# Decoder layer with experts: key/value products in split precision, a narrow-weight router, split weight loads and a new order of work

### What does this kernel compute?

```python
x = x + rglru(layernorm(x))      # xr,y = x W_xy; conv of 4 taps; two sigmoid gates; scan over 64 steps; gelu(y)*h @ W_resid
x = x + attention(layernorm(x))  # per sequence of 64: keys/values from a context of 64 and from x itself
x = x + experts(layernorm(x))

def attention(x):                # ctx: the context of the sequence
    k = concat(ctx, x @ wk.T); v = concat(ctx, x @ wv.T)
    return softmax((x @ wq.T) @ k.T / 16) @ v @ wo.T

def experts(x):                  # E = 8 experts, F = 256
    inh = sigmoid(x @ Wr / temperature)          # logits: 8 per token
    w = golden_weights(inh)                      # exp(-|inh-1/e|/0.1) in a zone, else the two best; normalized
    h = silu(x @ Wg[e]) * (x @ Wu[e])
    return sum_e w[e] * (h @ Wd[e])
```

### Which lines change?

- New keys and values: `x2t` and the folded weights `qk`, `vo` are kept as `hi` and `lo` parts, and `k_new` and `v_new` use `split_product`. ScalarE rounds (`round_t2`), and VectorE subtracts (`rest_of_t2` per block, `rest_of_fold` twice in all). Scores still read the float32 `x2t`.
- Router: the weights, padded to 32 columns, are now the stationary operand, and each tile writes 32 rows of the result; ScalarE copies it (`take_logits`), and one transpose per block turns it back.
- Early expert steps: the down product goes to the last two banks of `pF`, so that the first half of the next gate/up waits only for the hidden products before it, and the second half for the accumulation.
- Expert weights come in two transfers (gate and up; down), each with its own rounding on ScalarE. The transfers of `w1` and `w_r` move from ScalarE's queue to SyncE's.
- Buffers are shared to make room (`gelu_y` with `tnh`; `x2t_hi`, `x2t_lo` with others), with the waits for it.
- The written order of all engines is changed, above all through the first twenty steps.

```diff
             def k_new(b, n):
                 if b == 0:
                     pe.wait_ge(s_ctx_taken, FOLDED)
-                pe.wait_ge(t_taken[1].sem, t_taken[1].at(b, C))
-                product(pS[n][:, 0:WIDTH[b]], lambda k: qk[:, k, chunk(n)],
-                        lambda k: x2t[:, k, 0:WIDTH[b]], knew_done.sem)
+                    pe.wait_ge(s_fold_lo, 2)
+                w = WIDTH[b]
+                pe.wait_ge(t_taken[1].sem, t_taken[1].at(b, n + 1))
+                pe.wait_ge(t2_lo.sem, t2_lo.at(b, C))
+                split_product(pS[n][:, 0:w], lambda k: qk_hi[:, k, chunk(n)], lambda k: qk_lo[:, k, chunk(n)],
+                              lambda k: x2t_hi[:, k, 0:w], lambda k: x2t_lo[:, k, 0:w], knew_done.sem)
...
                 for t in range(2 * n, 2 * n + 2):
-                    product(pS[1][:, D * (t % 2):D * (t % 2) + D], lambda k: x2t[:, k, chunk(t)],
-                            lambda k: vo[:, k, :], vnew_done.sem if t % 2 else None)
+                    split_product(pS[1][:, D * (t % 2):D * (t % 2) + D], lambda k: x2t_hi[:, k, chunk(t)],
+                                  lambda k: x2t_lo[:, k, chunk(t)], lambda k: vo_hi[:, k, :], lambda k: vo_lo[:, k, :],
+                                  vnew_done.sem if t % 2 else None)
...
             def router(b):
-                for t in range(TILES[b]):
-                    product(pS[0][:, E * t:E * t + E], lambda k: x3t[:, k, chunk(t)], lambda k: w_r[:, k, :],
-                            router_done.sem if t == TILES[b] - 1 else None)
+                for k in range(C):
+                    for t in range(TILES[b]):
+                        last = pe.matmul(pS[0][LOGIT * t:LOGIT * t + LOGIT, 0:P], w_r[:, k, :], x3t[:, k, chunk(t)],
+                                         start=(k == 0), stop=(k == C - 1))
+                last.then_inc(router_done.sem, 1)
+
+            def logits_transpose(b):
+                rows = LOGIT * TILES[b]
+                pe.wait_ge(logits_taken.sem, logits_taken.at(b, 1))
+                pe.transpose(pS[0][:, P:P + rows], logits[0:rows, :], ident[0:rows, 0:rows]).then_inc(logits_done.sem, 1)
...
             def half_of_gate_up(n, u):
-                elif PARTS[n] == 2 and PARTS[n - 1] == 2:
-                    pe.wait_ge(hraw_done.sem, hraw_done.at(n - 1, u + 1))
-                    if u == 0 and n <= EARLY:
-                        pe.wait_ge(acc_done.sem, acc_done.all(n - 1))
-                else:
+                elif PARTS[n] == 1 or u == 0:
+                    pe.wait_ge(hraw_done.sem, hraw_done.at(n - 1, 1))
+                elif n > EARLY:
                     pe.wait_ge(hraw_done.sem, hraw_done.all(n - 1))
-                    if n <= EARLY and (PARTS[n - 1] == 2 or (PARTS[n] == 2 and u == 1)):
-                        pe.wait_ge(acc_done.sem, acc_done.all(n - 1))
...
         def down_bank(n, half):
-            return pF[half] if PARTS[n] == 2 else pF[2]
+            return pF[2 + half]
...
+            def round_t2(b, c):        # ScalarE
+                act.activation(x2t_hi[:, c, 0:w], pS[c][:, 0:w], ACT.Copy).then_inc(t2_hi.sem, 1)
+            def take_logits(b):        # ScalarE
+                act.activation(logits[0:rows, :], pS[0][0:rows, 0:P], ACT.Copy).then_inc(logits_taken.sem, 1)
+            def rest_of_t2(b, c):      # VectorE
+                dve.tensor_tensor(x2t_lo[:, c, 0:w], pS[c][:, 0:w], x2t_hi[:, c, 0:w].bitcast(F32), ALU.subtract)\
+                    .then_inc(t2_lo.sem, 1)
+            def rest_of_fold(n):       # VectorE
+                dve.tensor_tensor((qk_lo, vo_lo)[n][:], bank_of("f", 0, n)[:].rearrange("p (k d) -> p k d", k=C),
+                                  (qk_hi, vo_hi)[n][:].bitcast(F32), ALU.subtract).then_inc(s_fold_lo, 1)
```

More of the change, by code:

```diff
@@ L337, in _ @@
             load_context(5)
[L338 to L341, removed]
+            for c in range(2):
+                load_expert(2, c)
+            for c in range(2):
+                load_expert(3, c)
+            for c in range(2):
+                load_expert(4, c)
+            for c in range(2):
+                load_expert(5, c)
             load_context(6)
             load_context(7)
[L344 to L351, removed]
+            for c in range(2):
+                load_expert(6, c)
+            for c in range(2):
+                load_expert(7, c)
+            for c in range(2):
+                load_expert(8, c)
+            for c in range(2):
+                load_expert(9, c)
+            for c in range(2):
+                load_expert(10, c)
+            for c in range(2):
+                load_expert(11, c)
+            for c in range(2):
+                load_expert(12, c)
+            for c in range(2):
+                load_expert(13, c)
             for blk in range(NB):
@@ L446, in _ @@
                 round_x3(1, c)
-            rest_of_h(3, 0)
             for c in range(2):
                 rest_of_x3(1, c)
+            for c in range(2):
+                expert_lo(4, c)
+            rest_of_h(3, 0)
             inverse_deviation(1, 2)
+            inverse_deviation(0, 4)
             for c in range(2):
                 rest_of_h(4, c)
+            rest_of_h(5, 0)
+            expert_lo(4, 2)
             for c in range(2):
-                expert_lo(4, c)
-            expert_lo(4, 2)
-            rest_of_h(5, 0)
+                expert_lo(5, c)
             for c in range(2):
@@ L460, in _ @@
             for c in range(2):
-                rest_of_h(6, c)
-            for c in range(2):
                 round_x3(2, c)
@@ L465, in _ @@
                 rest_of_x3(2, c)
+            for c in range(2):
+                rest_of_h(6, c)
             inverse_deviation(1, 3)
@@ L475, in _ @@
             rest_of_h(8, 0)
+            for c in range(2):
+                round_x3(3, c)
+            for c in range(2):
+                rest_of_x3(3, c)
             rest_of_h(9, 0)
@@ L478, in _ @@
             rest_of_h(9, 1)
-            for c in range(2):
-                expert_lo(6, c)
+            expert_lo(6, 1)
             expert_lo(6, 2)
@@ L506, in _ @@
                 rest_of_h(17, c)
-            for c in range(2):
-                expert_lo(8, c)
             rest_of_h(18, 0)
-            expert_lo(8, 2)
+            expert_lo(8, 1)
             rest_of_h(18, 1)
@@ L516, in _ @@
                 rest_of_h(21, c)
-            rest_of_h(22, 0)
+            for c in range(2):
+                rest_of_h(22, c)
+            for c in range(2):
+                rest_of_h(23, c)
             for c in range(2):
                 expert_lo(9, c)
-            rest_of_h(22, 1)
-            for c in range(2):
-                rest_of_h(23, c)
             expert_lo(9, 2)
@@ L528, in _ @@
                 rest_of_h(26, c)
+            rest_of_h(27, 0)
             expert_lo(10, 0)
-            for c in range(2):
-                rest_of_h(27, c)
+            rest_of_h(27, 1)
             expert_lo(10, 1)
-            expert_lo(10, 2)
             rest_of_h(28, 0)
@@ L536, in _ @@
                 rest_of_h(29, c)
+            expert_lo(10, 2)
+            for c in range(2):
+                expert_lo(11, c)
+            expert_lo(11, 2)
             for c in range(2):
@@ L547, in _ @@
             for c in range(2):
-                rest_of_h(34, c)
-            for c in range(2):
                 expert_lo(12, c)
             expert_lo(12, 2)
+            for c in range(2):
+                rest_of_h(34, c)
             rest_of_h(35, 0)
@@ L723, in _ @@
             softplus_exp()
-            round_w_xy(0)
+            for c in range(2):
+                round_w_xy(c)
             for c in range(2):
                 take_t1(0, c)
-            round_w_xy(1)
             for c in range(2):
@@ L775, in _ @@
                 square(1, c)
-            for c in range(2):
-                root(1, c)
-            gelu(1, 0)
+            take_vctx(1, 1)
+            take_kctx(2, 0)
+            root(1, 0)
+            take_kctx(2, 1)
             for c in range(2):
                 take_t3(0, c)
+            root(1, 1)
+            gelu(1, 0)
+            take_logits(0)
             for c in range(2):
-                take_kctx(2, c)
-            take_kctx(3, 0)
+                take_kctx(3, c)
             route_tanh(0)
-            gelu(1, 1)
-            take_kctx(3, 1)
             for c in range(2):
                 take_kctx(4, c)
+            gelu(1, 1)
             route_exponentials(0)
@@ L793, in _ @@
                 take_t1(2, c)
-            expert_hi(2)
+            silu(1, 0)
+            expert_hi(2, 0)
+            take_xr(2, 0)
             for c in range(2):
[L796 to L801, removed]
+                round_t2(1, c)
+            take_t2(1, 0)
+            take_xr(2, 1)
+            take_t2(1, 1)
             silu(2, 0)
+            round_h(1, 0)
             for c in range(2):
                 sigmoid(2, 0, c)
-            round_h(1, 0)
+            take_knew(1, 0)
```

(248 more changed lines are left out.)

362 lines of the change are left out of this document (204 added, 158 removed).

### What does the profiler show before the change?

The page is one execution under the profiler, slowest core; times in us unless marked ns, Lnnn a source line. Parts: engine busy times, 40 slices in busy tenths (PEclk is TensorE's granted clock), DMA queues, the critical chain, the costliest instruction groups (busy, mean ns, idle before and its releaser), DMA issues.

```text
span 436.7 us, 6915 instructions
## 1 busy us (share of the span) xinstructions
PE 419.3 (96%) x2544; PEld 356.7 (82%) x2544; DVE 256.8 (59%) x648; ACT 238.5 (55%) x375; POOL 176.9 (41%) x161
## 2 busy tenths in 40 slices
PE   2999999999999989999999999999999999999996
PEld 1876579678868779788898899898898998989886
DVE  4687788849696578957659547343333332443333
ACT  3787993697567984769465534432422423323421
POOL 1231533254505316241652752642452354354552
PEclk9999999999999999999999999999999999999999
DMA  7714031022003000010020100020020010020602
GB/s 260 270 50 121 0 103 44 2 72 74 2 1 110 12 24 2 2 36 38 1 74 2 72 2 0 2 72 2 0 74 0 2 74 0 2 73 2 193 2 72
DMA packets 9649, 21.16 MB, mean 48 GB/s; under 512 B 1040, under 2 KB 5904, under 8 KB 9616
## 3 DMA queue, kind: packets, MB, share of 16 engines
q1 hardware_dynamic: 9040, 20.19, 13.6%
q10 hardware_dynamic: 576, 0.54, 0.4%
HBM read 18.63 MB, written 2.10 MB: 47 GB/s over the span
## 4 chain that ended last, share of the span: by engine, by line
PE 61%; ACT 2%; DVE 1%; issue 1%; POOLq 0%; DVEq 0%
PE bank L1049 54%; PE bank L1041 5%; PE bank L1062 1%; PE bank L1183 1%; PE bank L1201 1%; PE bank L1100 0%; ACT vs L654 0%; POOLq L114 0%; ACT L601 0%; ACT L615 0%; DVE sig L1568 0%; ACT tnh L620 0%; ACT mult L629 0%; DVE sig L1575 0%; ACT L634 0%
## 5 line engine op out<-in xcount | busy, mean ns | idle before, releaser
L1049 PE MATMUL bank<-x3t_parts,w_hi 128*128 128x512 f32 (+1 forms) x640 | 167.6, 351 | 0.6 <-ACT keys L645 0.6
L401 POOL TENSOR_TENSOR h_lo<-h_raw,h_hi 128x512 fp32r<-128x512 f32 x64 | 82.2, 1295 | 165.7 <-ACT h_hi L713 156.3
L1049 PEld LDWEIGHTS bank<-x3t_parts,w_hi 128*128 128x128 f32 x640 | 110.3, 189 | 16.5 <-issue 2.7
L1049 PE MATMUL bank<-x3t_parts,w_lo 128*128 128x512 f32 (+1 forms) x320 | 111.1, 347 | 0.0
L1685 DVE TENSOR_TENSOR h_raw<-bank,h_raw 128x512 f32<-128x512 f32 x64 | 43.7, 689 | 95.7 <-ACT h_raw L709 78.1
L709 ACT ACTIVATE h_raw<-bank 128x512 f32<-128x512 f32 x64 | 37.7, 598 | 94.7 <-PE bank L1049 94.6
L1049 PE MATMUL bank<-w_hi,h_hi 128*128 128x256 f32 x256 | 73.9, 289 | 0.1
L1696 DVE SCALAR_TENSOR_TENSOR x_all<-bank,combine,x_all 128x256 f32<-128x256 f32 x128 | 55.4, 478 | 31.5 <-PE bank L1049 31.3
L1049 PE MATMUL bank<-w_lo,h_hi 128*128 128x256 f32 x256 | 71.5, 279 | 0.0
L1049 PE MATMUL bank<-w_hi,h_lo 128*128 128x256 f32 x256 | 71.5, 279 | 0.0
L1049 PEld LDWEIGHTS bank<-x3t_parts,w_lo 128*128 128x128 f32 x320 | 60.5, 189 | 7.7
(11 more groups left out here) (130 smaller groups left out, 581.2 us busy)
## 6 DMA issues: line engine op xcount, KB each, us to landing
w_raw<-w_experts SPq DMA_DIRECT2D x14, 768.0 KB, 4.3
out<-x_all SPq DMA_DIRECT2D x8, 256.0 KB, 5.3
x_all<-x SPq DMA_DIRECT2D x1, 1792.0 KB, 12.1
ctx_in<-ctx_t SPq DMA_DIRECT2D x3, 512.0 KB, 5.4
h_raw<-ctx_t SPq DMA_DIRECT2D x2, 512.0 KB, 8.7
ctx_in<-ctx_t SPq DMA_DIRECT2D x3, 256.0 KB, 3.1
w_raw<-w_xy SPq DMA_DIRECT2D x2, 256.0 KB, 5.5
w<-w_stage ACTq DMA_DIRECT2D x1, 512.0 KB, 5.6
```

The source lines that it names most:

```text
L401: pool.tensor_tensor(hidden(h_lo, n, f), hidden(h_raw, n, f), hidden(h_hi, n, f).bitcast(F32), ALU.subtract).then_inc(hlo_done.sem, 1)
L1049: last = pe.matmul(dst, p(k), q(k), start=(n == 0), stop=(n == 3 * C - 1))
```

### How fast was the old version?

| what | value |
|---|---|
| profiled execution | 438.39 us, span 436.7 us |
| granted TensorE clock | 1.0 of full speed in every slice |
| TensorE (PE) busy | 419.3 us, 96% |
| VectorE (DVE) busy | 256.8 us, 59% |
| ScalarE (ACT) busy | 238.5 us, 55% |
| GpSimd (POOL) busy | 176.9 us, 41% |
| PE busy in 0 to 10 us | 1.42 us |
| PE busy in 40 to 200 us | 156.02 of 160 us |
| PE busy in 200 to 400 us | 200.00 of 200 us |
| PE busy in 400 to 437 us | 32.96 us |

### What happened to the run time?

About level: a run takes 0.44% less time than it did.

The changed kernel takes 437.96 us (median of 14 runs, 437.69 to 438.33), the kernel before 439.54 us in the same comparison (14 runs, 438.48 to 442.8). The ratio is 0.9956, with a 95% interval of 0.9938 to 0.9973: faster by some 1.6 us, or 0.4%.

The account below looks back on a forecast made before the run. TensorE was taken to bound the kernel (436.7 us); 9 to 10.5 us of work removed, against 1 to 2 us of new pauses, gave a forecast of 430.3 us, range 426.5 to 435.

Parts of the forecast that it names:

- TensorE bounds the kernel: Whole kernel: TensorE is busy for 419.3 of 436.7 us, so columns taken off it come off the end almost whole.
- The work taken off TensorE: New keys, new values and router over 16 tiles: TensorE loses 9 to 10.5 us of work.
- The router's part: Router, 6.3 us in all before: 64 new instructions at 1.9 to 3.8 us plus five transposes give back 2.0 to 3.8 us.
- The keys' part: New keys: twelve fp32r instructions take 2.75 us against 3.43 us for four tiles, saving 2.7 us over 16 tiles.
- The values' part: New values: twelve fp32r instructions take 1.41 us against 1.92 us for two tiles, saving 4.1 us over 16 tiles.
- 1 to 2 us of new pauses: TensorE pauses from added VectorE and ScalarE work and a longer path to the keys, mostly covered: 1 to 2 us.
- The start and the tail: Start and end of the kernel: some 13 us of idle time stay about as they are.
- The way to the other side: First 200 us: most of about 13 us added VectorE and ScalarE work falls on the path, about 442 us; slower: 0.04.

### Why was the prediction right about the work and wrong about the time?

The forecast was 430.3 us with a range of 426.5 to 435 us; 437.96 us lies outside, and the odds of 0.87 for a gain of over 0.5% were too high. The gain is 0.44% or 1.6 us, with an interval of 0.27 to 0.62%, and only some 0.7 us where both kernels had the full granted clock (profiled executions of 438.39 and 437.69 us).

**TensorE bounds the kernel: right**, both before (419.3 of 436.7 us busy) and after (415.6 of 435.9 us).

**The work taken off TensorE, forecast as 9 to 10.5 us: nearly right, 8.4 to 8.9 us by the starts of the matmuls.** The router's part, forecast as 2.0 to 3.8 us, is about 3.4 us: 6.8 us before (64 instructions, mostly 0.112 us apart), and 3.4 us after, made of 0.56 to 0.58 us per block (without a wait behind it in block 3) and 0.6 us for the five transposes. The keys' part, forecast as 2.7 us, is about 2.5 us. The values' part was forecast as 4.1 us and is about 2.5 us: the eight float32 instructions for two tiles were priced at 1.92 us from the chain of waits, but that piece reaches to 187.72 us, and the fp32r product behind them had started at 187.37 us, so the change from one kind of product to the other is counted in it. In the timeline of the kernel before, six of them from the same stage last 1.46 us:

```profile
186.26 1.46 PE L1041 MATMUL bank<-vo,x2t 128*128 128x256 f32 x6
```

With 0.38 us for one alone, that is (1.46 - 0.38) / 5 = 0.216 us from start to start, and 1.73 us for eight, against 1.41 us for the twelve fp32r products in their place. "FP8 and Floating Point Precision" of the Trainium skill, in "TensorE Precision Notes", has true float32 as four passes through the array. The trace agrees: a float32 matmul of 512 columns shows as two instructions of 0.429 us, 3.7 times the 0.234 us of one fp32r product, so three products save about a fifth.

**"1 to 2 us of new pauses": the step that failed.** It took the looser bank waits and the half steps of the expert layer, put in between, for cover against the work added on VectorE and ScalarE. A pause is here what the starts of the matmuls leave over when each gets the usual distance of its form. Up to the last 1,068 matmuls, which both kernels have in the same order (the common end), TensorE's pauses grew by 6.9 us, from 15.3 to 22.2 us, and were shown in parts:

- With key and value products put back to plain float32 the kernel takes 439.55 us, so the split, which saves 5.0 us of TensorE work, moves the end by only 1.6 us. With the split products kept and only the ten subtractions that make the rest of `x2t` on VectorE left out it takes 435.56 us: the subtractions, with the keys' wait for them, cost 2.4 us. They stand in VectorE's queue ahead of an expert step's hidden product, which started at 182.27 us, and at 178.72 us without them; the last values ahead of that step's down product started at 183.81 us and the down product at 185.07 us, and without the subtractions it starts at once. Leaving out the extra copy on ScalarE as well changes nothing (435.67 us).
- With the router put back as well the kernel takes 441.79 us, so the router gives 2.2 of its 3.4 us.
- That last kernel, which has all the old products with the new order, bank waits and weight transfers, is 2.6 us slower than the kernel before on the same chip (439.24 us), and 3.3 us at full granted clock. Of this the addresses below are 1.4 to 1.6 us. From TensorE's first matmul to the common end it takes 258.8 us against 257.0 us, so what is left of the change brings no cover on balance, it loses 1.0 us by the medians and 1.8 us by the traces, where slower early down products may have a part. One such place is known: in the kernel before 0.86 us of gate products stood between block 3's keys and scores; in the new order nothing does, and TensorE waits there for 0.78 us with old and new products alike.

**What the sum left out: where tensors lie.** The larger router tensors (192 bytes more of weights and 512 of logits in each partition) moved the hidden-product tensors, which the down products read, by 704 bytes, and every down product then ran at 0.120 us per matmul instead of 0.116 to 0.117 us. With the addresses put back the kernel takes 436.33 us, and with a gap of 64 bytes 436.32 us, 1.6 us less either way. The 972 last matmuls, the same in each, take 155.61 us in the changed kernel and 154.25 us with addresses put back. No wait shows in these stretches.

**The main cause** of the small gain is thus that some 8.9 us of freed TensorE time met 6.9 us of new pauses, of which the ten subtractions are the largest part that was isolated (2.4 us), and a slowdown by addresses (1.6 us by the medians; the common end alone is 1.2 us longer than before): the span fell by 0.8 us. About 1.1 us of the products' gain, 1.2 us of the router's and 1.0 to 1.8 us of the new order were measured, and of these only the 0.78 us ahead of the scores is traced to a wait. The new order, its bank waits and the weights in two transfers were not run apart, so which of them loses stays open. Another likely part of the new order's loss is this stretch of VectorE and of GpSimd in the changed kernel (timelines):

```profile
72.82 3.38 DVE L1625 TENSOR_SCALAR xn<-x_all,mv,rstd 128x256 f32<-128x256 f32 x4
```

```profile
73.47 2.58 POOL L429 TENSOR_TENSOR w_lo<-w_raw,w_hi 128x512 fp32r<-128x512 f32 x2 [0.76 <-ACT w_hi L757]
```

Four normalizations, for which the kernel before needs some 1.3 us at this place (eight in 2.68 us), take 3.38 us while GpSimd works on weights, and TensorE waits for them. With all old products in the new order they also take 3.38 us. "SBUF — State Buffer" of the Trainium skill, in "SBUF: two separate sides", has VectorE, in a two-port mode or with two SBUF inputs, and GpSimd share one pair of ports under an exclusive lock, held for the whole instruction. The trace agrees: single normalizations of 0.41 us last up to 1.48 us only beside a GpSimd instruction. No run moved the weights away, so its price is open.

**The start and the tail, some 13 us of idle time forecast to stay: right.** TensorE's longest wait at the start was 6.9 us before and 7.1 us after. Behind the common end the kernel before took 8.2 us and the changed one 8.2 us.

**The way to the other side** (all the added helper work on the path, 442 us) came true in part: of about 13 us of added work, the ten subtractions put 2.4 us on the path.

### What carries over to other kernels?

Freed time of the bound engine counts only as far as the helpers' queues let it close up: price each added helper instruction by what stands behind it in its queue, not only by who reads its result. Take the price of a product from start to start within a row of its kind, not from a piece of the chain that ends at a change of kind. After a change of buffer sizes, compare the spacing of untouched matmuls; if it grew, try a small gap ahead of the tensors they read (here 64 bytes).

### What was not expected of the hardware?

The spacing of down-product matmuls depends on where the hidden-product tensors start. At the old place, 704 bytes lower, it is 0.116 to 0.117 us; at the changed kernel's place 0.120 us; 64 bytes higher again 0.117 us. The two good places differ by 768 bytes, and both from the bad one by 64 bytes when multiples of 128 are taken off. Other places were not run, and in the kernel before no gap was tried. Over the 768 such matmuls, at 0.003 us each, this is about 2.3 us by estimate and 1.6 us as measured; 480 of them lie in the common end, which is 1.4 us shorter with the addresses put back. Products that don't read these tensors keep their spacing: 0.227 us for most gate and up matmuls of 512 columns in both kernels.
